# Adding the attention mask on VectorE instead of by a TensorE product

## The diff under test

VectorE adds the mask to a bank of scores, PSUM to a new SBUF buffer `sm`; the reduction and the exponentials read `sm`. The mask products are left out, and with them the bfloat16 identity that they used. A bank of scores is released by the add (`sm_done`) and not by the exponentials (`p_done`).

```diff
-        identb = sb("identb", [128, 128], BF16)
+        sm = [asb(f"sm{i}", [128, 4, 128]) for i in range(2)]
...
 def exps(e, t, hp):
-    last = act.activation(pr[hp][:, k, :], sc[hp][:, k * 128:(k + 1) * 128], ACT.Exp,
+    last = act.activation(pr[hp][:, k, :], sm[hp][:, k, :], ACT.Exp,
                           scale=rn[e % 2][t][:, h:h + 1], bias=nb[hp][:, k:k + 1])
...
 def maxima(e, t, hp):
     dve.wait_ge(s_done, q + 1)
+    after(dve, p_done, q - 1)
+    dve.tensor_tensor(sm[hp][:, :, :], sc[hp][:, :].rearrange("p (k j) -> p k j", k=4),
+                      mask[:, t, :].unsqueeze(1).broadcast_to([128, 4, 128]), ALU.add).then_inc(sm_done, 1)
+    dve.wait_ge(sm_done, q + 1)
     after(dve, nb_done, q - 1)
-    dve.tensor_reduce(mx[hp][:, :], sc[hp][:, :].rearrange("p (k j) -> p k j", k=4),
-                      AX.X, ALU.max).then_inc(mx_done, 1)
+    dve.tensor_reduce(mx[hp][:, :], sm[hp][:, :, :], AX.X, ALU.max).then_inc(mx_done, 1)
...
 def scores(e, t, hp):
-    after(pe, p_done, q - 1)
+    after(pe, sm_done, q - 1)
-    pe.matmul(sc[hp][:, :], identb[:, :],
-              mask[:, t, :].unsqueeze(1).broadcast_to([128, 4, 128]),
-              start=True, stop=False, skip_group_check=True)
     ...                       # the score products: start=False becomes start=True
```

More of the change, by code:

```diff
@@ L339, in block_kernel @@
         (ht_done, hl_done, qk_done, sqk_done, ss_done, ssm_done, lss_done, est_done, step_done, rn_done,
-         rot_done, add_done, kn_done, tq_done, tk_done, qT_done, kT_done, v_done, vs_done, s_done, mx_done,
+         rot_done, add_done, kn_done, tq_done, tk_done, qT_done, kT_done, v_done, vs_done, s_done, sm_done, mx_done,
          nb_done, p_done, tp_done, pT_done, o_done, rd_done, on_done, to_done, oT_done, wo_done, xr_done,
@@ L343, in block_kernel @@
              sem("a_" + n) for n in (
-                 "ht hl qk sqk ss ssm lss est step rn rot add kn tq tk qT kT v vs s mx nb p tp pT o rd on to oT "
+                 "ht hl qk sqk ss ssm lss est step rn rot add kn tq tk qT kT v vs s sm mx nb p tp pT o rd on to oT "
                  "wo xr ac asq avar aln arstd b1 ahf hf hfl").split()]
@@ L432, in _ @@
             pool.wait_ge(s_set_pool, 5)
-            pool.wait_ge(s_ident, 16)
-            pool.tensor_copy(identb[:, :], ident[:, :])
             def head_delta(f, h, k):
@@ L1559, in scores @@
                         last = pe.matmul(sc[hp][:, cols], qe[rows, k, 0:128], ke[rows, k, 0:128],
-                                         start=False, stop=True, skip_group_check=True)
+                                         start=True, stop=True)
                     else:
```

## The program it belongs to

```python
def local_attention(q, k, v):
    bq = q.reshape(b, h, w, WINDOW, d) * QK_SCALE
    bk, bv = (look_around(bk), look_around(bv))          # the window before and this one: 128 keys
    sim = jnp.einsum('bhwid,bhwjd->bhwij', bq, bk)
    mask = (i < j) | (i > j + WINDOW) | (j == -1)
    sim = jnp.where(mask, -jnp.finfo(sim.dtype).max, sim)
    attn = jax.nn.softmax(sim, axis=-1)
    out = jnp.einsum('bhwij,bhwjd->bhwid', attn, bv)
    return out.reshape(b, h, n, d)

for l in range(DEPTH):                                   # DEPTH = 2; wqkv, wo, w1, w2 differ by layer
    x = _layer(x, wqkv[l], ...)                          # x + attention @ wo, then x + gated ffn
```

## Baseline

| | |
|---|---|
| median of 3 runs | 408.32 us (406.89 to 409.52) |
| the profiled execution | 407.39 us, span of its slowest core 405.6 us (cores 401.2 to 405.6) |
| TensorE (PE) busy | 333.1 us, 82% |
| VectorE (DVE) busy | 322.7 us, 80% |
| ScalarE (ACT) busy | 259.7 us, 64% |
| GpSimd (POOL) busy | 187.9 us, 46% |
| exponentials (L798) | 48.6 us in 128 |
| maxima (L1127) | 21.9 us in 32 |

### Profiler output for the unedited kernel

One profiled execution on the slowest core, in us unless ns is written; L12 is line 12 of the kernel. 1 busy time (PEld: TensorE's weight loads), 2 busy tenths in 40 slices (PEclk: granted clock), 3 DMA queues, 4 the chain that ended last, 5 costly groups with the idle time before them and its releaser, 6 DMA issues.

```text
span 405.6 us, 5950 instructions; the slowest of 8 cores (401.2 to 405.6 us)
## 1 busy us (share of the span) xinstructions
PE 333.1 (82%) x1889; PEld 225.2 (56%) x1889; DVE 322.7 (80%) x517; ACT 259.7 (64%) x520; POOL 187.9 (46%) x222
## 2 busy tenths in 40 slices
PE   3851975769658793868979989999999999999966
PEld 2621322225213331434558778887888888787845
DVE  3488999998999999996586978879797896874722
ACT  2796564876644463424655777877879687787743
POOL 3022645456667666574283654727364281532000
PEclk9995596996997989886968999999999999999996
DMA  6770000000000000000000000000000000000000
GB/s 139 178 200 2 2 0 0 0 1 0 0 2 0 1 1 0 0 0 0 2 0 2 3 0 2 0 2 2 2 0 2 0 2 2 15 2 14 2 13 14
DMA packets 10189, 6.14 MB, mean 15 GB/s; under 512 B 4801, under 2 KB 9263, under 8 KB 10159
## 3 DMA queue, kind: packets, MB, share of 16 engines
q1 hardware_dynamic: 10015, 5.70, 5.9%
q0 software_dynamic: 144, 0.07, 0.2%
HBM read 5.31 MB, written 0.52 MB: 14 GB/s over the span
## 4 chain that ended last, share of the span: by engine, by line
PE 48%; DVE 28%; issue 8%; SPq 7%; ACT 5%; POOL 2%; DMA 0%; POOLq 0%; DVEq 0%; ACTq 0%
DVE hst L998 13%; PE bank L1486 13%; PE dbu L1525 8%; DVE dbu L992 6%; SPq L402 5%; PE bank L1563 4%; PE bank L1559 4%; PE bank L1438 3%; ACT dA L594 3%; PE bank L1624 3%; PE bank L1601 3%; PE bank L1671 2%; PE bank L1605 2%; DVE cv L963 2%; PE bank L1553 2%
## 5 line engine op out<-in xcount | busy, mean ns | idle before, releaser
L465 POOL TENSOR_TENSOR hst<-hst,cs 128x1024 f32<-128x1024 f32 x32 | 77.1, 2410 | 59.4 <-DVE hst L998 54.6
L998 DVE TENSOR_TENSOR_SCAN hst<-dA,dbu 128x1024 f32<-128x1024 f32 x32 | 73.1, 2286 | 1.4 <-ACT dA L594 0.3
L1438 PE MATMUL bank<-hst,ident 128*128 128x512 f32 x128 | 69.7, 676 | 3.0 <-DVE z L1018 3.0
L1486 PE MATMUL bank<-wqkv,hT 128*128 128x512 f32 x144 | 51.1, 468 | 6.1 <-DVE rot_b L1105 6.1
L798 ACT ACTIVATE pr<-bank,nb,rn 128x128 f32<-128x128 f32 x128 | 48.6, 479 | 3.9 <-DVE nb L1132 3.8
L1413 PE MATMUL bank<-parts,sel 96*128 96x512 bf16 x32 | 14.0, 436 | 41.8 <-DVE dbu L992 41.6
L594 ACT ACTIVATE dA<-delta,a_neg 128x510 f32<-128x510 f32 x64 | 42.4, 710 | 7.2 <-DVE hst L998 5.7
L1438 PEld LDWEIGHTS bank<-hst,ident 128*128 128x128 f32 x128 | 28.0, 221 | 32.6 <-issue 26.3
L599 ACT ACTIVATE cs<-bank 128x512 f32<-128x512 f32 x32 | 19.0, 594 | 42.0 <-PE bank L1416 29.7
L992 DVE TENSOR_TENSOR dbu<-du,bank 128x1024 f32<-128x1024 f32 x32 | 39.3, 1227 | 4.7 <-PE bank L1413 2.5
L509 POOL TENSOR_TENSOR rot_a<-rot_a,rot_b 128x512 f32<-128x512 f32 x32 | 40.5, 1278 | 4.9 <-DVE rot_b L1105 4.2
(11 more groups left out here) (176 smaller groups left out, 722.9 us busy)
## 6 DMA issues: line engine op xcount, KB each, us to landing
wqkv_whole<-in_wqkv SPq DMA_DIRECT2D x2, 768.0 KB, 7.1
w_whole<-in_w SPq DMA_DIRECT2D x2, 341.0 KB
wo<-in_wo SPq DMA_DIRECT2D x1, 512.0 KB
out<-so SPq DMA_DIRECT2D x4, 128.0 KB, 1.8
wmod<-in_wmod SPq DMA_DIRECT2D x1, 384.0 KB, 6.2
xin<-in_x SPq DMA_DIRECT2D x2, 128.0 KB, 4.0
w_in<-in_W_in SPq DMA_DIRECT2D x1, 256.0 KB, 6.6
xin<-in_x SPq DMA_DIRECT2D x1, 256.0 KB, 7.7
```

The lines of the kernel that those rows point to most:

```text
L465: pool.tensor_tensor(tile, tile, cs[n % 2][:, :].unsqueeze(1).broadcast_to([128, HALVES, TOK]), ALU.mult).then_inc(hc_done, 1)
L998: dve.tensor_tensor_scan(hst[n % RING][:, :, :].rearrange("p k s -> p (k s)"), dA[n % 2][:, :, :, :].rearrange("p k b s -> p (k b s)"), db ...
L1438: last = pe.matmul(yp[k][:, :], ident[:, :], hst[n % RING][:, k, :], start=(n == 0), stop=(n == STATE - 1))
L1486: last = pe.matmul(out, left[i], right[j], start=start and n == 0, stop=stop and n + 1 == len(pairs))
```

## Measured

The edit cost 3.5% of the run time.

The changed kernel took 422.49 us (median of four runs, 420.85 to 424.33) beside 408.05 us for the kernel before: 1.0353 times the time, with a 95% interval of 1.0297 to 1.0410. The forecast had been 411.0 us, between 404 and 418.

A forecast was written before the change was run, and what follows sets the result against it. TensorE was taken to bound the kernel, busy 20.00 of 20 us. The saving lost plus 0.2 to 0.3 us in about seven steady items and some 1 us in first and last made about 3 us more: 411.0 us, between 404.0 and 418.0.

The forecast's parts named there:

- the sum for VectorE: VectorE's work per item: 20.0 us before, 2.6 us net added, then 22.6 us, 97% of TensorE's 23.2 us.
- The durations of the add: VectorE's add of the mask per score bank: 0.69 us, or a step of 0.72 us with the reduction's wait.
- The reduction from SBUF: VectorE's maxima per bank, read from SBUF: 0.61 us against 0.69 us, half of 1.22 us for 1024 elements.
- What TensorE would save: Four mask products per item at 0.23 us each: 0.92 us less, leaving TensorE alone 23.2 us per item.
- the saving would be lost: TensorE, now early, waits for later biases, exponentials and normalised rows, which takes back the 0.92 us per item.
- The steady items: About seven items in which VectorE's delays take back 0.92 us and cost 0.2 to 0.3 us more each.
- The slower side: TensorE's operands come late, VectorE's order sets the pace: 25.2 us per item, 417 us; slower by over 1%: chance 0.39.

## Review

### Why the prediction was wrong

The forecast was no change to slightly slower (411.0 us); the kernel became 3.5% slower (422.5 us).

- **The main cause.** Two small VectorE instructions that read SBUF were held until the GpSimd instruction that was running had ended. The add moved VectorE's bias instruction (128x4, two operands in SBUF) under GpSimd's long instructions: it took 3.49 us once and up to 1.38 us in the later items (an item is the attention of one sequence in one layer), 507 ns in the mean instead of 228. TensorE idled 2.63 us behind the longest hold and then ran about ten microseconds at a granted clock of 0.51. With the adds kept and the holds taken out (maxima in PSUM, GpSimd's long weight subtractions later, the clamp on the sums of squares as a reduction) the kernel took 407.8 us: some 14 us less. The last two edits alone took the kernel before from 407.4 to 402.6 us. So with both kernels treated, add instead of products costs about 5 us, and the other nine or so of the 14.4 us are holds, and their sequel, that the change brought on. Most of the 5 us lies in the first item (3.3 us in the profiled runs), where the granted clock was 0.80 with the add and 0.93 with the products; why is open. One edit at a time recovered only part: the maxima in PSUM alone gave 416.1 us, with the hold passed on to the clamp (756 ns in the mean instead of 415); the moved GpSimd instructions alone gave 415.5 us, with both instructions still held. How much is the low clock and how much the wait was not separated.
- **The step that failed** is the sum for VectorE: 20.0 us of work per item, 2.6 us added, 22.6 us in all, taken from busy time as if durations stayed. The durations of the add (0.72 us a step) were right, but an instruction of 0.16 us became one of up to 3.49 us. The sign stood in the profile before: the clamp on the sums of squares took between 174 and 1650 ns there for the same 16 columns, and the bias instruction between 0.16 and 0.75 us.
- **The reduction from SBUF** was to be 0.08 us cheaper per bank, by halving the time of one over 1024 elements. It took 686 ns, and 685 ns from PSUM before. That is 0.3 us an item, a small miss.
- **What TensorE would save** was right: 0.92 us per item forecast, 0.8 us measured when the mask was left out altogether (23.3 instead of 24.1 us for an item). And it was right that the saving would be lost: with the products put back beside the add the kernel took 422.1 us, where it took 422.5 us without them.
- **The steady items** were forecast 0.2 to 0.3 us longer than before, since TensorE would wait for VectorE's later results. Without the holds the five items behind the second took 24.45 us in the mean instead of 24.27, 0.2 us more; with the holds they took 25.6 us.
- **The slower side** was priced at 417 us, by VectorE setting the pace with its waits kept at 25.2 us per item, a figure given without a sum, and the range ended at 418. An item at the lower clock, 31.98 us instead of 25.53, was in none of the cases; that item alone is 6.5 us.

The Trainium skill has the rule, in "SBUF — State Buffer", section "Who interferes with whom": a VectorE instruction with two SBUF inputs contends with a GpSimd instruction that reads SBUF, one in a two-port mode (which `tensor_scalar` can enter) with any, whichever starts first has the shared ports for its whole length, and `tensor_reduce` does not contend. The traces agree: the holds looked at ended within 0.03 us of GpSimd's instruction, the bias instruction took 162 ns throughout with one SBUF input, and the clamp 170 ns as a reduction.

### What to carry to other kernels

Before adding work to VectorE, look for small instructions on it whose duration varies at a fixed shape, and set their starts against the GpSimd timeline: a hold counts as busy time of the engine that is held, and the chain of waits showed the longest one here only as `issue`, without a cause. An engine that is 45% busy and off the critical path can still stop another; put its long instructions where the other has none that can be held, or give those one operand from PSUM. When a change moves a tightly interleaved order, price the case that an instruction falls under the longest one of the neighbour, and the clock behind it.

### What the runs showed of the hardware

- A small instruction is not spared: one over 4 columns that started 0.03 us after one over 1536 took 3.49 us and ended 0.03 us after it.
- A hold is handed on. With the bias instruction freed, the clamp on the sums of squares rose from 415 to 756 ns in the mean; with the longest GpSimd instruction moved by one place, the clamp took 3.16 us under it.
- The kernel before carried a loss of its own: with that clamp as a reduction and the long weight subtractions later it went from 407.4 to 402.6 us with the mask products untouched, of which about 1.2 us can be TensorE's wait for a GpSimd subtraction that stood behind a long one.
